# One token's weighted values moved to GpSimd, with all five rows summed by TensorE

## The diff under test

The product of the second query token (t = 1, `POOL_T`) is made by GpSimd, as soon as VectorE has normalised the weights. The addition of rows 2 and 3 to rows 0 and 1 is left out for this token, and TensorE sums all five rows (20 matmuls instead of 12). VectorE goes from token 0 straight to token 2; to keep the count of `rows_ready`, it adds one to it by hand before token 2's addition.

```diff
--- before.py
+++ after.py
@@ -336,6 +336,8 @@
         slots_ready = sem("slots_ready")
         pool_products = sem("pool_products")
         pool_products_used = sem("pool_products_used")
+        weights_ready = sem("weights_ready")
+        pool_weighted = sem("pool_weighted")
         route_ready = sem("route_ready")
         gathered = [sem(f"gathered{t}") for t in range(T)]
 
@@ -377,6 +379,7 @@
             return first + (2 * t + 2 if t < T - 1 else 2 * T - 1)
 
 
+        POOL_T = 1
         PRODUCTS_1 = 3 * NW + 1 + 2 * T + T + T + 1
         OUT_1 = PRODUCTS_1 + 4 * T
 
@@ -614,6 +617,13 @@
                 pool.tensor_tensor(pool_prod[t % 2][:, 0:n, :], qkv1[:, 0:n, 0:INNER],
                                    qkv1[:, t, INNER:2 * INNER].unsqueeze(1).to_broadcast([P, n, INNER]),
                                    ALU.mult).then_inc(pool_products, 1)
+
+            pool.wait_ge(weights_ready, 1)
+            pool.wait_ge(product_read, PRODUCTS_1 + 3 * T)
+            pool.tensor_tensor(weighted1[POOL_T].rearrange("p s (h d) -> p s h d", h=H1),
+                               qkv1[:, :, 2 * INNER:].rearrange("p s (h d) -> p s h d", h=H1),
+                               S1[:, POOL_T, :, :].rearrange("p h s -> p s h").unsqueeze(3).to_broadcast([P, T, H1, D1]),
+                               ALU.mult).then_inc(pool_weighted, 1)
             pool.wait_ge(slots_ready, 2)
             for t in range(T):
                 pool.indirect_dma_start(xs1, bass.IndirectOffsetOnAxis(ap=slotu[:, 0, t:t + 1], axis=0),
@@ -971,8 +981,11 @@
             assert n_turn[0] == TURNED_1
 
             for t in range(T):
-                pe.wait_ge(rows_ready, R0 + 1 + 3 * T + t + 1)
-                sum_turned([weighted1[t % 3][:, i, :] for i in (0, 1, 4)], KI)
+                if t == POOL_T:
+                    pe.wait_ge(pool_weighted, 1)
+                else:
+                    pe.wait_ge(rows_ready, R0 + 1 + 3 * T + t + 1)
+                sum_turned([weighted1[t % 3][:, i, :] for i in (range(T) if t == POOL_T else (0, 1, 4))], KI)
                 if t >= 1:
                     project(OT, t - 1, a1wo_s, 0, C, n + t, KI)
             project(OT, T - 1, a1wo_s, 0, C, n + T, KI)
@@ -1700,6 +1713,7 @@
             step(dve.tensor_scalar(hs1[:, 1, :], hs1[:, 0, :], 1e-6, None, ALU.max))
             step(dve.reciprocal(hs1[:, 2, :], hs1[:, 1, :]))
             step(dve.tensor_tensor(flat1, flat1, spread(hs1[:, 2, :], T, 2), ALU.mult))
+            dve.sem_inc(weights_ready, 1)
 
             dve.wait_ge(product_read, n_mm[0])
 
@@ -1714,11 +1728,15 @@
                 if t >= 3:
 
                     dve.wait_ge(turned, TURNED_1 + t - 2)
-                step(dve.tensor_tensor(pr.rearrange("p s (h d) -> p s h d", h=H1),
-                                       qkv1[:, :, 2 * INNER:].rearrange("p s (h d) -> p s h d", h=H1),
-                                       spread(S1[:, t, :, :].rearrange("p h s -> p s h"), D1, 3), ALU.mult))
-
-                dve.tensor_tensor(pr[:, 0:2, :], pr[:, 0:2, :], pr[:, 2:4, :], ALU.add).then_inc(rows_ready, 1)
+                if t != POOL_T:
+                    step(dve.tensor_tensor(pr.rearrange("p s (h d) -> p s h d", h=H1),
+                                           qkv1[:, :, 2 * INNER:].rearrange("p s (h d) -> p s h d", h=H1),
+                                           spread(S1[:, t, :, :].rearrange("p h s -> p s h"), D1, 3), ALU.mult))
+                    if t == POOL_T + 1:
+
+                        dve.sem_inc(rows_ready, 1)
+
+                    dve.tensor_tensor(pr[:, 0:2, :], pr[:, 0:2, :], pr[:, 2:4, :], ALU.add).then_inc(rows_ready, 1)
                 if t >= 2:
                     attended(t - 2)
             attended(T - 2)
```

## The computation

```python
q = (x @ Wq).reshape(b, n, HEADS, DIM_HEAD).transpose(0, 2, 1, 3)
kv = x @ Wkv
...
q = _l2norm(q)
k = _l2norm(k)
logits = jnp.einsum('bhid,bhjd->bhij', q, k) * SCALE - SCALE
p = jnp.exp(logits)
row_sums = jnp.clip(p.sum(axis=-1, keepdims=True), EPS)
out = jnp.einsum('bhij,bhjd->bhid', p, v) / row_sums
out = out.transpose(0, 2, 1, 3).reshape(b, n, INNER)
return out @ Wo
```

## The kernel as it stood

| | before |
|---|---|
| median of 3 runs | 652.34 us |
| the three runs | 652.34, 653.12, 649.87 us |
| span of the profiled execution, first to last instruction | 650.4 us |
| mean granted TensorE clock, share of full speed | 0.898 |
| PE busy | 515.5 us (79%) |
| DVE (VectorE) busy | 303.0 us (47%) |
| ACT (ScalarE) busy | 246.0 us (38%) |
| POOL (GpSimd) busy | 82.2 us (13%) |

### Its profile

The page is one execution under the profiler, slowest core; times in us unless marked ns, Lnnn a source line. Parts: engine busy times, 40 slices in busy tenths (PEclk is TensorE's granted clock), DMA queues, the critical chain, the costliest instruction groups (busy, mean ns, idle before and its releaser), DMA issues.

```text
span 650.4 us, 7735 instructions
## 1 busy us (share of the span) xinstructions
PE 515.5 (79%) x2350; PEld 342.0 (53%) x2350; DVE 303.0 (47%) x647; ACT 246.0 (38%) x640; POOL 82.2 (13%) x112
## 2 busy tenths in 40 slices
PE   3999999999994884831999999993791773599980
PEld 1875866857843453630567776773330763254440
DVE  0146664656658389870122222222699964011224
ACT  3456556565562311310433333331395121133320
POOL 2200201302100000014000000003440001100003
PEclk9999999999997897955999999998796795699995
DMA  8988000000201200007999989901597016479932
GB/s 291 346 335 308 1 1 0 0 0 1 66 1 53 78 0 0 1 23 252 359 378 376 331 309 306 304 33 41 194 370 266 1 58 218 121 276 375 368 107 89
DMA packets 66734, 107.91 MB, mean 166 GB/s; under 512 B 4096, under 2 KB 52888, under 8 KB 66704
## 3 DMA queue, kind: packets, MB, share of 16 engines
q1 hardware_dynamic: 64064, 100.32, 44.7%
q0 software_dynamic: 2640, 7.21, 3.2%
HBM read 97.69 MB, written 9.83 MB: 165 GB/s over the span
## 4 chain that ended last, share of the span: by engine, by line
PE 64%; DVE 21%; issue 5%; DMA 4%; ACT 3%; POOL 2%; SPq 0%; POOLq 0%; DVEq 0%; ACTq 0%
PE bank L661 12%; PE bank L886 9%; PE bank L895 9%; PE bank L773 5%; PE bank L679 5%; PE bank L905 5%; PE bank L916 4%; PE bank L867 4%; PE bank L652 3%; PE bank L787 3%; DVE arena L1278 2%; DVE arena L1672 2%; DVE arena L1336 2%; DVE S L1673 2%; DMA arena<-in_x_dram 2%
## 5 line engine op out<-in xcount | busy, mean ns | idle before, releaser
L661 PE MATMUL bank<-arena 128*128 128x256 f32 (+1 forms) x360 | 85.1, 384 | 0.0
L773 PE MATMUL bank<-arena 128*128 128x256 f32 (+1 forms) x212 | 75.6, 507 | 3.0 <-ACT arena L1116 2.2
L1599 DVE TENSOR_TENSOR arena<-bank,arena 128x256 f32<-128x256 f32 x25 | 10.6, 425 | 142.4 <-PE bank L895 95.1
L661 PEld LDWEIGHTS bank<-arena 128*128 128x128 f32 (+1 forms) x360 | 66.8, 194 | 7.8
L679 PE MATMUL bank<-arena 128*128 128x512 f32 x144 | 67.6, 593 | 0.0
L1191 ACT ACTIVATE arena<-arena 128x512 f32<-128x512 f32 x50 | 29.9, 629 | 89.9 <-DVE arena L1578 57.5
L886 PE MATMUL bank<-arena 128*128 128x512 f32 x136 | 62.7, 605 | 0.9 <-ACT arena L1172 0.9
L895 PE MATMUL bank<-arena 128*128 128x256 f32 x272 | 61.6, 380 | 1.5 <-ACT arena L1191 1.5
L773 PEld LDWEIGHTS bank<-arena 128*128 128x128 f32 x212 | 41.3, 204 | 29.8 <-issue 21.9
L895 PEld LDWEIGHTS bank<-arena 128*128 128x128 f32 x272 | 50.4, 190 | 8.4 <-ACT arena L1191 1.7
L571 POOL COPY arena<-arena 128x588 f32 x36 | 28.6, 802 | 135.4 <-PE bank L653 117.2
(11 more groups left out here) (233 smaller groups left out, 773.1 us busy)
## 6 DMA issues: line engine op xcount, KB each, us to landing
arena<-in_L_ffn_W_dram SPq DMA_DIRECT2D x34, 1024.0 KB, 9.1
arena<-in_L_ffn_W_dram SPq DMA_DIRECT2D x16, 2048.0 KB, 12.4
arena<-in_x_dram SPq DMA_DIRECT2D x6, 2016.0 KB, 14.7
arena<-xs SPq DMA_DIRECT2D x25, 128.0 KB, 8.7
ys<-arena POOLq DMA_DIRECT2D x25, 128.0 KB, 5.7
xs<-zeros SPq DMA_DIRECT2D x1, 2176.0 KB, 18.7
arena<-in_L_ffn_b_dram SPq DMA_DIRECT2D x17, 128.0 KB, 9.0
xs<-zeros SPq DMA_DIRECT2D x1, 1664.0 KB, 20.4
```

Source lines behind the costliest of these rows:

```text
L661: ins = pe.matmul(b_conv[p % 2][:, 0:C], patchT[0:kn, p % 2, k, :], convT[0:kn, k, :], start=(k == 0), stop=(k == NCH - 1))
L773: ins = pe.matmul(b_mm[n % 4][:, 0:hi - lo], xt[:, k, t * P:(t + 1) * P], w_s[:, k, lo:hi], start=(k == 0), stop=(k == chunks - 1 and bias ...
```

## Expected

PE's sums in the second attention's value weighing were taken as the path: 5.7 us of later start behind GpSimd's product plus 2.0 us of extra PE rows, 7.7 us, gives 660.0 us, between 654.5 and 662.5.

## Timing with the edit

New time over old: 1.0099, so slower.

The changed kernel takes 658.88 us (median of 4 runs, 658.2 to 660.18) against 652.68 us for the kernel before (median of 4): the ratio is 1.0099, with a 95% interval from 1.0071 to 1.0126. That is 6.2 us or 1% slower, a small difference but clear of the spread. Predicted were 660.0 us, 7.7 us more than the median of 652.34 then known; the measured time is inside the predicted range.

A forecast was written before the change was run, and what follows sets the result against it.

The forecast's parts named there:

- VectorE's 4.1 us for the second token are not on the path: Second attention's value weighing: VectorE waits for PE's first projection anyway, so taking 4.1 us off VectorE brings nothing.
- a VectorE product stands still while GpSimd multiplies: Token 0's weighing: VectorE's product halts while GpSimd's runs, so PE starts its first sum 5.7 us later.
- whichever engine goes first, the order costs the same: Token 0's product and addition end at about 513.1 instead of 507.4 either way; GpSimd delaying the second sum costs nearly the same.
- the length of GpSimd's product: GpSimd's 128x2560 product for the second token: about 5.9 us by proportion to 128x1024 in 2.36 us, taken as 5.7.
- PE's extra rows cost 2.0 us: PE's sum for the second token: five rows instead of three, 8 more matmuls, 16 more records, adding 2.0 us.
- The strongest way to the other side: GpSimd's product hides behind PE's first sum, tokens 2 to 4 come forward, net 2 us gained: 650.5 us; faster 0.03.

## Afterwards

### Why the prediction was right, and where its size was off

The main cause of the slowdown: GpSimd's product (4.55 us) and VectorE's product for the token before it were issued together, and VectorE's stood still until GpSimd's was over, so that it took 7.22 instead of 2.82 us. These 4.40 us lie on the path, since PE's first sum waits for this token. The remaining 1.8 us of the 6.2 are PE's sixteen more records for the two extra rows. With the two engines' products put one behind the other by waits the kernel took 654.66 us against 651.99, 2.7 us more, near the 2.2 us that the five rows cost by themselves (653.77 against 651.55). "The stage" below runs from VectorE's last normalising product to ScalarE's square root for the norm, 31.10 us in the profile before and 37.24 us in the one after.

- The step "VectorE's 4.1 us for the second token are not on the path" was right. In the kernel before PE worked without a gap from 507.49 us until the projection that VectorE waits for. In the changed kernel VectorE's freed time became idle time (6.59 us before it reads that projection). With only its addition for this token taken away and the five rows on PE, VectorE's wait grew by 3.3 us and nothing was gained either.

- The step "a VectorE product stands still while GpSimd multiplies" was right, and it could be read from the kernel before: a product of 1536 elements, worth 1.69 us, had taken 3.30 us there, and ended 1.6 us late because GpSimd's instruction had that long to go. In the changed kernel 2.82 became 7.22 us. When GpSimd's instruction was made 0.79 us longer by another operand, VectorE's became 0.79 us longer as well. When VectorE's product started 0.25 us ahead of GpSimd's, it kept its 2.82 us and GpSimd's grew from 4.55 to 6.98 us. The page "SBUF — State Buffer" of the Trainium skill, section "Who interferes with whom", has this rule: a VectorE instruction with two inputs in SBUF, the on-chip memory, contends with a GpSimd instruction that reads SBUF, the ports that they share are an exclusive lock, and issue order decides which one blocks. By that rule either engine can be the one that stands; the traces show both cases and agree.

- The step "whichever engine goes first, the order costs the same" held for the two instructions of the first token: with GpSimd started between them, the addition took 5.62 instead of 1.22 us, and the stage 37.26 us against 37.24. With GpSimd started after the addition the total was nearly the same too (stage 37.47 us, ratio 1.0089), as the prediction had said for an order in which GpSimd holds back the second sum, but that was luck: VectorE's next product got in first, PE waited for GpSimd only 2.25 us, and 2.1 us more went to PE's clock, which stood at 1.2 GHz for 7.5 us instead of 3.4. The step does not hold for every order: with VectorE's next product kept back until GpSimd was done, the stage fell to 33.73 us. The prediction did not see that order.

- The step that missed in size is the length of GpSimd's product. It was put at 5.7 us, by proportion to its 128x1024 products of 2.36 us, and measured 4.55 us; the delay on VectorE was 4.40. This is 1.3 us of too much, nearly all of the difference between the predicted sum of 7.7 us and the stage's 6.14. The rate was carried over from an instruction with another form of operand: there a row of 512 numbers is repeated, here each weight is repeated for 64 neighbouring channels. With a row of 512 repeated in its place, the same 2560 elements took 5.34 us. So 0.8 us of the miss go with the operand and 0.4 us with the proportion itself; the delay was also 0.15 us shorter than the instruction behind which VectorE stood. The other operand also came from another tile, so that the form alone makes the 0.8 us is likely and not shown. The page "GPSIMD Engine Reference" of the Trainium skill, section 3.1, has about 2.6 cycles per element for an elementwise instruction of two inputs, measured there on an addition; at the 1.2 GHz of that section this is an estimate of 5.5 us here. It is near the 5.34 us of the one form and not the 4.55 us of the other, and for this kernel the measurement decides.

- The step "PE's extra rows cost 2.0 us" was near: 1.8 us, with the time lost to the low clock taken out. What the stage shows for it in one execution moves with the clock, since PE begins its sums at 1.2 GHz: the same 48 records took 7.25 and 8.39 us in two kernels, with the clock low for 3.4 and 5.8 us. In the profile of the changed kernel the low clock lasted 3.1 us, 0.16 us of time in its favour. Nothing in the prediction foresaw that, and it made the forecast's miss 0.16 us larger.

- The strongest way to the other side, that GpSimd's product hides behind PE's first sum and VectorE's freed time brings the later tokens forward, did not happen. The first half of it can be had by ordering the engines. The second half was not had by it: VectorE still waited 2.63 us for PE's first projection before it could go on to the later tokens, and the kernel stayed 2.7 us slower (ratio 1.0039).

What stays open is what sets the length of the low stretch of PE's clock. The first one ran from 3.1 to 5.8 us across the profiles of kernels that all let PE idle ahead of it, and the length of that idle time does not order them. Each kernel has one profile, so it is not known either how far the length varies between executions of the same kernel.

### What to carry to other kernels

In these rows a product moved from VectorE to GpSimd is not made beside VectorE's products of two operands in SBUF but between them. Look in the trace of the kernel as it is for an instruction of one engine that ends late by exactly what the other's still had to run, and put the whole GpSimd instruction on the path if VectorE's next product is on it. If the move is wanted all the same, give GpSimd its turn at a moment when VectorE's next product is not yet needed, and hold that product back with a wait of its own; leaving it to chance let an issue 0.25 us earlier decide. And first ask whether the relieved engine is what the stage waits for; here it was not. A total that comes out as forecast is no proof of the way to it: split the stage by waits and by clock before it is put down to one cause.

### What the runs showed of the hardware

- Of two products started 0.01 us apart, GpSimd's first, GpSimd's took its 4.55 us, the same as with no VectorE product beside it, and VectorE's took 4.40 us longer. With VectorE 0.25 us ahead, GpSimd stood for the rest of VectorE's 2.82 us, and VectorE's following addition then stood in its turn (5.34 instead of 1.23 us).
- GpSimd took 4.55 us for 2560 elements when each number of its second operand repeats for 64 neighbours, and 5.34 us when a row of 512 from another tile repeats.
- A signal that VectorE gives by hand between two instructions costs its own path about 0.1 us: the gap to the next product was 0.15 us, where it had been 0.03.
- After the same idle time of 21.8 us, PE's clock came back to 2.4 GHz after 3.1 us of sums in one profile and after 5.8 us in another, worth 1.3 us of time. In the kernel in which PE had to wait 2.25 us in the middle of its sums, the clock fell again to 1.2 GHz 0.4 us after they resumed, for 3.4 us, worth 1.7 us.
